# A graph network's second layer: table rows of four relations, four built columns per group

### What is the reference?

```python
h = jnp.maximum(_layernorm(x), 0.0)
x = x + _L0_gnn_ref(h, ...)              # first layer: softmax attention over edges
h = jnp.maximum(_layernorm(x), 0.0)      # this is h1
x = x + _L1_gnn_ref(h, ..., src, dst, etype)

# second layer, per edge e (412500 edges sorted by dst, 12500 nodes, width 32)
x = h[src]; y = h[dst]; c = w_comp[etype]          # 86 relations, 16 bases
msg = einsum('eb,ebo->eo', c, einsum('ei,bio->ebo', x, weight))
x_hat = x @ A1_w.T + A1_b
y_hat = y @ A2_w.T + A2_b + rel_emb[etype]
a = tanh(relu(sum(x_hat * y_hat, -1) / sqrt(32)))
nei = segment_sum(a[:, None] * msg, dst)
curr = h[src[last_e]] @ self_loop_weight           # last edge of each node
return relu(where(in_deg > 0, nei + curr, 0))
```

### What was edited?

A table row holds four relations instead of eight (22 rows of 165 floats per node instead of 11 of 297), so two conditional copies are left. Of the 24 columns four are built and 20 gathered. The h1 of a built column is found from two float32r parts, by 7 lows and 14 highs: 14 matmuls of 448 columns per built column, where 24 of up to 416 in bf16 were. One-hots have two buffers and are chosen two groups ahead; their codes are spelled after the products of a group. Four PSUM banks hold found rows and products.

```diff
-NE = 2
+NE = 4
 KG = K1 - NE
-R8 = 8
+R8, SHIFT = 4, 2
-LOWS, HIGHS, TALL = 8, 13, 2
+LOWS, SEVENTH = 7, 147
+HIGHS = J // LOWS
...
+        table1 = [rounded(f"table1_{i}", [P, LOWS, ROWS1], arena, ...) for i in range(2)]
+        onehot1 = [rounded(f"onehot1_{i}", [P, LOWS, NE * P], arena, ...) for i in range(2)]
...
-        based = [ps[:, i, 0:BASES * D] for i in (2, 4, 5)[0:NE]]
-        found1 = [ps[:, i, 0:HIGHS * D] for i in (2, 4, 5)[0:NE]]
+        based = [ps[:, i, 0:BASES * D] for i in (2, 4, 5, 7)[0:NE]]
+        found1 = [ps[:, i, 0:ROWS1].rearrange("p (c a) -> p c a", c=D) for i in (2, 4, 5, 7)[0:NE]]
...
             def choose(g):                                   # ScalarE
+                hot, whose = onehot1[g % 2][:, :, :], flat_e(which_r[g % 2])
                 act.wait_ge(s_spelled, g + 1)
-                if g > 0:
-                    act.wait_ge(s_found1, NE * g)
+                if g > 1:
+                    act.wait_ge(s_found1, NE * (g - 1))
+                    act.wait_ge(s_based, NE * (g - 1))
                 for a in range(LOWS):
-                    act.activation(onehot1[:, a, :], codes_n, ACT.Square, bias=neglow[:, a:a + 1])
+                    act.activation(hot[:, a, :], codes_n, ACT.Square, bias=neglow[:, a:a + 1])
...
             def edges1(g, b, turn, ...):
-                if g + 1 < GROUPS1:
-                    choose(g + 1)
+                if g + 2 < GROUPS1:
+                    choose(g + 2)
...
-            def base(g):                                     # TensorE
+            def spell1(g):
+                if g > 1:
+                    pe.wait_ge(s_fill, g - 1)
                 if g > 0:
-                    pe.wait_ge(s_fill, g)
+                    pe.wait_ge(s_hot, 2 * g - 1)
...
                 ins.then_inc(s_spelled, 1)
+
+            def base(g):
                 pe.wait_ge(s_hot, 2 * g + 2)
                 if g > 0:
                     pe.wait_ge(s_built, g)
                 for e in range(NE):
                     for a in range(LOWS):
-                        wide = HIGHS if a < TALL else HIGHS - 1
-                        for i in range(PARTS1):
-                            rows = table1[i][:, a:a + LOWS * (wide - 1) + 1:LOWS, :]
-                            ins = nc.tensor.matmul(found1[e][:, 0:wide * D], onehot1[:, a, e * P:(e + 1) * P], rows,
-                                                   start=a == 0 and i == 0, stop=a == LOWS - 1 and i == PARTS1 - 1)
+                        for i in range(2):
+                            ins = nc.tensor.matmul(found1[e], onehot1[g % 2][:, a, e * P:(e + 1) * P], table1[i][:, a, :],
+                                                   start=a == 0 and i == 0, stop=a == LOWS - 1 and i == 1)
                     ins.then_inc(s_found1, 1)
+                if g + 1 < GROUPS1:
+                    pe.wait_ge(s_hot, 2 * g + 3)
                 for e in range(NE):
                     pe.wait_ge(s_xrow, NE * g + e + 1)
...
                     pe.wait_ge(s_xT, NE * g + e + 1)
                     nc.tensor.matmul(based[e], xT, wbas.rearrange("i (b o) -> i o b", o=D), start=True, stop=True)
-                    nc.tensor.matmul(coefp[:, e, :], which_r[:, e, :], wrel, start=True, stop=True).then_inc(s_based, 1)
+                    nc.tensor.matmul(coefp[:, e, :], which_r[g % 2][:, e, :], wrel, start=True, stop=True).then_inc(s_based, 1)
+                if g + 2 < GROUPS1:
+                    spell1(g + 2)
...
             def messages(g, b, landed, ...):                 # VectorE
-                for i in range(3):
+                for i in range(SHIFT):
                     half = (R8 >> (i + 1)) * D
...
-                    if i < NE and g + 1 < GROUPS1:
-                        pick_row(g + 1, i)
+                    if g + 1 < GROUPS1:
+                        for e in range(i * NE // SHIFT, (i + 1) * NE // SHIFT):
+                            pick_row(g + 1, e)
```

More of the change, by code:

```diff
@@ L66 @@
 S0, H0 = 0, 1
-PC, BATCH, PARTS0, PARTS1 = 18, 4, 2, 3
+PC, BATCH, PARTS0 = 18, 4, 2
 AHEAD0 = 6
@@ L70 @@
 KP = K - PC
-LOWS, HIGHS, TALL = 8, 13, 2
 FP = D + 1
+LOWS, SEVENTH = 7, 147
+HIGHS = J // LOWS
 COLS0 = (GROUPS - NB) * PC
 BATCHES0 = COLS0 // BATCH
-LOWS0 = 7
-SEVENTH = 147
-HIGHS0 = J // LOWS0
 TAIL0 = 6
@@ L81 @@
 EPS = 1e-5
-assert 2 * (GROUPS - NB + 1) == J and PB == 2 * R8 and CN % 2 == 0 and GROUPS1 % 2 == 0 and 0 < KT < K1
-assert J == LOWS * (HIGHS - 1) + TALL and J == LOWS0 * HIGHS0 and HIGHS0 % 2 == 0 and HIGHS0 <= NS and all(j * SEVENTH >> 10 == j // LOWS0 for j in range(J)) and COLS0 % BATCH == 0 and 2 * BATCH <= PC - AHEAD0 + 1 and HIGHS <= NS
+assert 2 * (GROUPS - NB + 1) == J and R8 == 1 << SHIFT and PB == 4 * R8 and CN % 2 == 0 and GROUPS1 % 2 == 0 and 0 < KT < K1
+assert J == LOWS * HIGHS and HIGHS % 2 == 0 and HIGHS <= NS and all(j * SEVENTH >> 10 == j // LOWS for j in range(J)) and COLS0 % BATCH == 0 and 2 * BATCH <= PC - AHEAD0 + 1
 assert E <= EP and T * (P - 1) < E and N <= NP and EP % EB == 0 and J % SB == 0
@@ L242, in build @@
         place_at[0] = -(-place_at[0] // 8) * 8
-        onehot = [rounded(f"onehot{i}", [P, LOWS0, BATCH * P], arena, place_at[0] + i * LOWS0 * BATCH * P)
+        onehot = [rounded(f"onehot{i}", [P, LOWS, BATCH * P], arena, place_at[0] + i * LOWS * BATCH * P)
                   for i in range(2)]
-        place_at[0] += 2 * LOWS0 * BATCH * P
-        ROWS = FP * HIGHS0
+        place_at[0] += 2 * LOWS * BATCH * P
+        ROWS = FP * HIGHS
         HEAD = TAIL0 * ROWS
-        TAILS = -(-(LOWS0 - TAIL0) * ROWS // 8) * 8
+        TAILS = -(-(LOWS - TAIL0) * ROWS // 8) * 8
         heads = [rounded("part_high", [P, HEAD], shared, 0), rounded("part_low", [P, HEAD], h, 0)]
@@ L257, in part_tail @@
         def part_tail(i):
-            return tails[i][:, 0:(LOWS0 - TAIL0) * ROWS].rearrange("p (a c b) -> p a c b", a=LOWS0 - TAIL0, c=FP)
+            return tails[i][:, 0:(LOWS - TAIL0) * ROWS].rearrange("p (a c b) -> p a c b", a=LOWS - TAIL0, c=FP)
         def part_of_low(i, a):
@@ L263, in build @@
         spare0 = agg[:, :, :].rearrange("p j c -> p (j c)")
[L264 to L267, removed]
+        picked = [spare0[:, i * HIGHS * FP:(i + 1) * HIGHS * FP].rearrange("p (c a) -> p c a", c=FP) for i in range(2)]
+        spare0 = spare0[:, 2 * HIGHS * FP:]
+        high0 = [spare0[:, i * PC * HIGHS:(i + 1) * PC * HIGHS].rearrange("p (k a) -> p k a", a=HIGHS) for i in range(2)]
+        spare0 = spare0[:, 2 * PC * HIGHS:]
         codes_s = [spare0[:, i * BATCH * P // 2:(i + 1) * BATCH * P // 2].bitcast(fp16) for i in range(2)]
@@ L280, in build @@
         hT = take([TB, P], bf16)
+        OF_BUILT = place_at[0]
         of_built = take([3 * GROUPS1 * NE // 2 + 1]).bitcast(fp16)
@@ L283, in build @@
             "p (g e) -> p g e", e=NE) for i in range(3))
-        table1 = [take([J, D // 2], bf16)]
         centered = zeros[:, 0:JQ * D].rearrange("p (j c) -> p j c", c=D)
@@ L289, in build @@
         g1 = take([2, K1, W1])
+        place_at[0] = -(-place_at[0] // 8) * 8
+        ROWS1 = HIGHS * D
+        table1 = [rounded(f"table1_{i}", [P, LOWS, ROWS1], arena, place_at[0] + i * LOWS * ROWS1) for i in range(2)]
+        place_at[0] += 2 * LOWS * ROWS1
+        onehot1 = [rounded(f"onehot1_{i}", [P, LOWS, NE * P], arena, place_at[0] + i * LOWS * NE * P) for i in range(2)]
+        place_at[0] += 2 * LOWS * NE * P
+        assert place_at[0] <= OF_BUILT
         at, tiles = 0, []
@@ L294, in build @@
         z1, r1, r1t, contx, r1t_tail, contx_tail = tiles
-        after_tiles = at
         lg = take([K1])
@@ L322, in build @@
         xT = part(built, [P])[0:D, :]
-        which_r = part(built, [NE, P])[0:RELS, :, :]
+        which_r = [part(built, [NE, P])[0:RELS, :, :] for _ in range(2)]
+        th = part(built, [K1])
         work = part(built, [BASES * D])
         by_base = work.rearrange("p (o b) -> p o b", b=BASES)
-        picked1 = work[:, 0:HIGHS * D].rearrange("p (a c) -> p a c", c=D)
+        picked1 = work[:, 0:ROWS1].rearrange("p (c a) -> p c a", c=D)
         by_rel = part(built, [NE, Y])
@@ L329, in build @@
         high1 = part(built, [NE, NS])
[L330 to L334, removed]
         xTs = view(J * 2 * D, [2, JQ * P])[0:D, :, :]
@@ L349, in build @@
         x0b = sum0[:, 1:]
-        found = [ps[:, i, 0:ROWS].rearrange("p (c a) -> p c a", a=HIGHS0) for i in (2, 3, 6, 7)]
+        found = [ps[:, i, 0:ROWS].rearrange("p (c a) -> p c a", a=HIGHS) for i in (2, 3, 6, 7)]
         zp = ps[:, 0:2, :].rearrange("p b c -> p (b c)")[:, 0:Y * (K1 + 1)].rearrange("p (c k) -> p c k", k=K1 + 1)
@@ L356, in build @@
         which = ps[:, 6, 0:K1 * R8].rearrange("p (k a) -> p k a", a=R8)
-        bits = [ps[:, 6, K1 * R8 + i * K1:K1 * R8 + (i + 1) * K1].bitcast(u32) for i in range(3)]
-        avp = ps[:, 7, K1:2 * K1]
-        th = ps[:, 7, 0:K1]
-        based = [ps[:, i, 0:BASES * D] for i in (2, 4, 5)[0:NE]]
```

(83 more changed lines are left out.)

### What does the profiler show before the change?

One profiled execution on the slowest core, in us unless ns is written; L12 is line 12 of the kernel. 1 busy time (PEld: TensorE's weight loads), 2 busy tenths in 40 slices (PEclk: granted clock), 3 DMA queues, 4 the chain that ended last, 5 costly groups with the idle time before them and its releaser, 6 DMA issues.

```text
span 7630.0 us, 71861 instructions
## 1 busy us (share of the span) xinstructions
PE 5196.3 (68%) x23275; PEld 3501.9 (46%) x23308; DVE 5497.2 (72%) x9011; ACT 2893.1 (38%) x4413; POOL 5524.7 (72%) x5822
## 2 busy tenths in 40 slices
PE   0008999999999999857565556655655555665553
PEld 0007888888888888723222222222222222222222
DVE  8437877787878787755477777777777777777772
ACT  0004444444444444446433333333333333333331
POOL 5777777777777777754377777777777777777776
PEclk9999999999999999978766666666666666666665
DMA  4422222222222222279755555555555555555552
GB/s 110 105 54 60 49 61 49 61 49 61 53 58 49 61 55 55 60 284 397 266 168 166 163 166 163 165 167 165 166 166 166 166 163 164 165 164 167 166 166 55
DMA packets 385899, 991.49 MB, mean 130 GB/s; under 512 B 168502, under 2 KB 213859, under 8 KB 364916
## 3 DMA queue, kind: packets, MB, share of 16 engines
q0 software_dynamic: 237984, 522.17, 28.2%
q1 hardware_dynamic: 147539, 464.72, 16.6%
HBM read 590.03 MB, written 395.35 MB: 129 GB/s over the span
## 4 chain that ended last, share of the span: by engine, by line
POOL 49%; DVE 20%; issue 17%; DMA 11%; PE 2%; ACT 1%; DVEq 0%; POOLq 0%; SPq 0%
POOL arena L742 48%; DVE arena L1645 9%; DMA arena<-layer_rows,edge_row_index 7%; DMA layer_rows<-arena 3%; DVE arena L1607 2%; DVE aggregate_nodes L1605 2%; DVE arena L1640 2%; DVE h_nodes L1639 2%; POOL dst_score_at_starts L778 1%; PE ps L1163 1%; DVE h_nodes L1638 1%; DVE arena L1564 0%; DVE arena L1542 0%; PE ps L1172 0%; DVE ps L1641 0%
## 5 line engine op out<-in xcount | busy, mean ns | idle before, releaser
L742 POOL DMA_INDIRECT arena<-layer_rows,edge_row_index x5316 | 5041.9, 948 | 1710.3 <-issue 1660.3
L1075 PE MATMUL ps<-part_high,onehot 128*128 128x462 f32 x5184 | 1948.9, 376 | 4.1 <-ACT onehot L889 4.1
L1075 PE MATMUL ps<-part_low,onehot 128*128 128x462 f32 x5184 | 1940.9, 374 | 0.0
L1163 PE MATMUL ps<-arena,weights_and_zeros 128*128 128x384 bf16 (+1 forms) x2144 | 824.8, 385 | 1196.4 <-ACT aggregate_nodes L995 1196.4
L1075 PEld LDWEIGHTS ps<-part_low,onehot 128*128 128x128 f32 x5184 | 982.4, 189 | 113.5
L1075 PEld LDWEIGHTS ps<-part_high,onehot 128*128 128x128 f32 x5184 | 976.8, 188 | 107.8 <-ACT onehot L889 4.3
L1645 DVE COPY_PREDICATED arena<-ps,arena 128x3072 f32<-128x3072 uint32 (+2 forms) x405 | 904.3, 2233 | 29.2 <-DVE arena L1607 1.8
L1163 PEld LDWEIGHTS ps<-arena,weights_and_zeros 128*128 128x128 bf16 x2144 | 237.9, 111 | 1434.5 <-ACT aggregate_nodes L995 1231.8
L1446 DVE TENSOR_TENSOR aggregate_nodes<-ps,aggregate_nodes 128x462 f32<-128x462 f32 x864 | 549.2, 636 | 471.6 <-PE ps L1075 464.3
L1163 PE MATMUL ps<-h_nodes,weights_and_zeros 128*128 128x384 bf16 (+1 forms) x2144 | 822.7, 384 | 0.0
L1163 PE MATMUL ps<-weights_and_zeros 128*128 128x384 bf16 (+1 forms) x2144 | 815.8, 380 | 0.0
(11 more groups left out here) (289 smaller groups left out, 7821.0 us busy)
## 6 DMA issues: line engine op xcount, KB each, us to landing
layer_rows<-arena SPq DMA_DIRECT2D x98, 1601.5 KB, 8.2
layer_scans<-weights_and_zeros SPq DMA_DIRECT2D x134, 768.0 KB, 4.1
arena<-layer_rows,edge_row_index POOLq DMA_INDIRECT x5316, 2.9
layer_scans<-arena SPq DMA_DIRECT2D x52, 1054.0 KB, 4.1
y_in_h_at_starts<-weights_and_zeros SPq DMA_DIRECT2D x52, 1023.0 KB
weights_and_zeros<-y_in_h_at_starts SPq DMA_DIRECT2D x134, 396.0 KB, 4.0
layer_rows<-weights_and_zeros SPq DMA_DIRECT2D x49, 64.0 KB
edge_row_index<-row_of_edge SPq DMA_DIRECT2D x134, 12.0 KB
```

The source lines that it names most:

```text
L742: pool.indirect_dma_start(tile, None, table, bass.IndirectOffsetOnAxis(ap=index, axis=0)) \
L1075: ins = nc.tensor.matmul(found[col % DEEP], onehot[n % 2][:, a, c * P:(c + 1) * P], part_of_low(i, a), start=a == 0 and i == 0, stop=a == ...
L1163: ins = nc.tensor.matmul(found1[e][:, 0:wide * D], onehot1[:, a, e * P:(e + 1) * P], rows, start=a == 0 and i == 0, stop=a == LOWS - 1 and ...
```

### How long did it take before?

| | |
|---|---|
| median of 3 runs | 7629.02 us (7627.26 to 7629.68) |
| the profiled execution's own time | 7631.59 us |
| its span | 7630.0 us |
| GpSimd busy | 5524.7 us (72%), 5316 gathers of 948 ns |
| VectorE busy | 5497.2 us (72%) |
| TensorE matmul busy | 5196.3 us (68%) |
| ScalarE busy | 2893.1 us (38%) |
| chain that ended last | GpSimd 49%, VectorE 20%, issue 17%, DMA 11%, TensorE 2% |

### What was expected?

It took one serial loop of finds, columns and row building to bound the second layer's edge loop: 7629 + 718 (loop) + 46 (table) = 8393 us. It predicted 8395 us, 8170 to 8540 in 8 of 10 cases.

### Faster or slower?

Change in run time: +10.2%.

The changed kernel takes 8404.51 us (8402.64 to 8404.64, 4 runs) against 7628.77 us; the ratio is 1.1017, with a 95% interval of 1.0997 to 1.1036. It is slower by 776 us. The profiled executions' spans are 8402.8 and 7630.0 us, 772.8 us apart.

The account below looks back on a forecast made before the run.

Parts of the forecast that it names:

- The gathers bounded the loop before: Second layer's edge loop: GpSimd's 22 row gathers, 1.23 us each, bound each group's 27.14 us.
- the other loop: Second layer's edge loop before the change: a second loop of finds, products and row building, barely shorter than the gathers.
- The saved gathers buy nothing: Two of 22 gathers per group go; GpSimd alone would allow 24.7 us, but the serial loop of four columns is longer.
- The new loop's length, 32.5 us: Second layer's edge loop: serial finds, columns, coefficient copy and building take 32.5 us against 27.14, over 134 groups +718 us.
- 56 finds: Finds of 448 columns per group: about 11 in 4.09 us at clock 0.50, 45 at 0.20 us; 13.2 us.
- four columns: Four built columns per group, each from transpose to coefficients, 2.95 us for the one shown; 12.6 us in all.
- coefficient copy and relation product: Step of each group's serial loop after the columns, estimated at 1.0 us.
- four multiplies and sums, to the next find: Row building in each group: four multiplies and sums of 0.69 us each with gaps, 5.7 us.
- Choosing the one-hots two groups ahead: Takes only the one-hots' wait off the serial loop; VectorE's other work and ScalarE's larger choices fit beside it.
- The larger table costs 46 us: Table rows grow from 3203 to 3566 floats per node, 18.2 MB more at 398 GB/s: +46 us.
- The sum has no other term: The forecast total is 7629 + 718 + 46 = 8393 us, from the edge loop and the table alone.

### Why was the prediction right?

The main cause of the 776 us: building four columns instead of two lengthened a serial loop between TensorE and VectorE beyond the time of the gathers. The finds of a group start only when the last group's four rows are built, because finds and products share PSUM banks (in one group read closely TensorE stands empty for 5.44 us until VectorE's last sum of a built row); then come 56 finds (the matmuls that look up h1), four columns one after the other, each with a transpose and its products, and the building of four rows. With two columns and everything else of the change kept, the kernel took 7642.73 us; with four columns and the finds released as soon as their own column is built, 7801.19 us instead of 8404.51.

- *The gathers bounded the loop before, and the other loop was close behind.* Right. Before, VectorE waited 5.8 us a group for gathered rows (750.6 us in 129 waits), and TensorE's transposes stood idle for only 1.1 us a group; after the change VectorE's wait for rows is gone from the longest ones, and it waits 8.3 us a group for the coefficients instead.
- *The saved gathers buy nothing.* Right. Twenty gathers at the 1.23 us of the forecast would allow 24.7 us a group (25.0 by the trace: 0.95 us of work and 0.30 between two); the loop takes 32.85 us, and GpSimd is busy for 18.89 us of the 33.30 of one group.
- *The new loop's length, 32.5 us, term by term.* The finds of the next group, the columns, the coefficient copy and the building were added up as if nothing overlapped. Right within 0.4 us: 32.85 us was the mean from one group's scan on VectorE to the next, and one group of 33.31 us, a longer one, splits as follows.

| step | forecast, us | measured in the group, us |
|---|---|---|
| 56 finds | 13.2 | 13.96 |
| four columns | 12.6 | 12.44 |
| coefficient copy and relation product | 1.0 | 1.02 |
| four multiplies and sums, to the next find | 5.7 | 5.89 |

  The finds were the term most off. The forecast had 11 of them at clock 0.50, in 4.1 us, and 45 at 0.20 us. In this group the clock stood at 0.50 for the first 5.17 us, in which 14 finds began, and the other 42 took 8.79 us at 1.00, 0.21 us each. Over all groups the finds took 13.7 us in the mean.

  That the difference to the loop before came out within 0.04 us (5.32 against 5.36) is in part luck: the 27.14 us of the one group read before lie 0.39 us under the mean of 27.53, and the 32.5 us lie 0.35 under 32.85.
- *Choosing the one-hots two groups ahead takes their wait off the loop, and the other work of ScalarE and VectorE fits beside it.* Right: before, TensorE waited 9 us a group for ScalarE's one-hots (1168.2 us in 130 waits); after, the finds wait for VectorE's last built row alone (5.44 us in one group), ScalarE's longer choices lie beside them, and the first transpose follows the last find without a wait for VectorE's pick.
- *The larger table costs 46 us.* It cost 39.8 us. Its stores were issued over 454.61 us instead of 414.79, 9.6% longer for 11.3% more bytes.
- *The sum has no other term.* One is missing, 20.6 us: the first group's columns are built before the loop runs, where no work on edges hides them. From the table's last store to the loop's first scan are 67.0 us before the change, 87.6 after, and 71.5 with two columns and all else of the change kept, so 16.1 of the 20.6 belong to the two more columns. The table's 6 us too many, the loop's 5 us too many and a rest that became 2 us shorter take 13 us of it back, so the total of 8395 us was closer to the measured one than its terms were: luck, though of small sums.

### What carries over to other kernels?

Before work is moved off the engine that bounds a loop, follow the work that replaces it around its own cycle, through every wait and every shared buffer, and compare that length with the bound: VectorE and GpSimd were free for a third of the period here or more, and it helped nothing. When such a cycle turns out too long, a finer release costs no work at all (a count for each column instead of one for four gave back 603 us), but the next cycle stands close behind. Here it runs through VectorE: with that release and half of the finds left out together, the kernel still took 7780.40 us, because the first transpose waited 4.40 us in one group for VectorE's first pick of a found row, which comes after the building.

### What did the runs show of the hardware?

Windows of one group of the changed kernel, cut where the granted clock changed: finds at 0.50, finds at 1.00, columns at 1.00, columns at 0.50. Columns of the view: stretch, its length, busy us (instructions) of TensorE, of its weight loads, of VectorE, ScalarE and GpSimd, clock, DMA share, GB/s.

```profile
5001.49:5006.66 5.17, 5.17 (x14) 4.61 (x15) 5.03 (x11) 5.14 (x6) 3.88 (x5) 0.50 0.65 171
5006.66:5015.45 8.79, 8.79 (x45) 7.89 (x43) 6.59 (x8) 0.97 (x3) 2.84 (x3) 1.00 0.16 39
5015.45:5020.31 4.86, 4.14 (x9) 0.90 (x7) 4.21 (x5) 0.54 (x2) 1.04 (x2) 1.00 0.00 0
5020.31:5027.89 7.58, 6.87 (x13) 2.55 (x12) 0.00 (x0) 0.54 (x2) 5.75 (x7) 0.50 0.28 67
```

The float32 product of a column by the bases (32 x 128 by 512) hardly followed TensorE's clock: 1.89 us from its start to the next matmul at a granted clock of 1.00 (2.4 GHz; 5016.08 to 5017.97) and 2.00 us at 0.50 (1.2 GHz; 5022.00 to 5024.00). The float32r finds did follow it: 0.37 us each at 0.50 (14 began in 5.17 us) and 0.21 us at 1.00 (42 in 8.79 us). So did the float32 product of the coefficients (86 x 128 by 49), 0.46 us at 0.50 (5024.00 to 5024.46) and 0.26 us at 1.00 (5017.97 to 5018.23). So it is not shown that float32 is the reason, though with 49 columns the loads of weights are a larger part of the second product. The product by the bases also reads its columns 32 floats apart, where the other two read theirs side by side; no run changed that, and the cause stays open.

The Trainium skill, FP8 and Floating Point Precision, section TensorE Precision Notes, says that true float32 makes four passes through the array. By that, and at one column a clock, which the finds keep at 1.2 GHz (448 columns in 0.37 us), an estimate for 512 columns is 2048 columns, 0.85 us at 2.4 GHz and 1.71 us at 1.2 GHz; the trace agrees at neither clock, and least at the higher one, where the product took 1.89 us.

In the changed kernel the clock fell to 0.50 not in the wait before the finds but already in the columns, at 5020.31 us in this group, while TensorE went from transpose to product with no idle time above 0.36 us before any of its matmuls. So the finds of all 134 groups began at 0.50, after the wait for the built rows (5.44 us here), and got the higher clock only later, after 5.17 us in this group.

Shorter gathered rows (660 bytes instead of 1188) did not make a gather cheaper for GpSimd: 945 ns each in the second layer's edge loop after, 946 ns before.
